# Eight-core macaron block: identity matmuls removed ahead of the first transposes, all engine orders remade

**Profile.** How to read it: one execution, slowest core, us unless ns; L and a number is a source line. 1 busy time by engine, 2 the same in 40 slices (tenths; PEclk the granted TensorE clock), 3 DMA queues, 4 the chain that set the end, 5 groups by cost and what they waited for, 6 DMA issues and landing times.

```text
span 186.9 us, 3962 instructions; the slowest of 8 cores (181.8 to 186.9 us)
## 1 busy us (share of the span) xinstructions
PE 170.4 (91%) x1546; PEld 136.7 (73%) x1546; DVE 127.3 (68%) x243; ACT 98.8 (53%) x177; POOL 56.4 (30%) x106
## 2 busy tenths in 40 slices
PE   6789999999799993987799999999999998799993
PEld 6657888997689992773366667566766776799993
DVE  0586659238785754389989998989988448574440
ACT  3154997009663113240276675849678975651740
POOL 7512598934213450024445010101006150013000
PEclk9957999999999999699889999999999999699999
DMA  6899200590025568587441445500211000000101
GB/s 129 251 339 317 87 4 0 62 49 0 2 84 201 156 156 178 153 241 226 130 126 33 127 118 150 139 1 28 61 59 32 32 28 4 0 0 0 60 0 56
DMA packets 21452, 17.84 MB, mean 95 GB/s; under 512 B 2137, under 2 KB 20922, under 8 KB 21434
## 3 DMA queue, kind: packets, MB, share of 16 engines
q1 hardware_dynamic: 20130, 17.05, 31.6%
q0 software_dynamic: 1088, 0.49, 4.6%
q10 hardware_dynamic: 216, 0.05, 0.1%
HBM read 11.87 MB, written 6.16 MB: 96 GB/s over the span
## 4 chain that ended last, share of the span: by engine, by line
PE 63%; DVE 17%; DMA 7%; POOL 3%; ACT 3%; SPq 3%; issue 2%; ACTq 0%; DVEq 0%; POOLq 0%
PE ring L822 25%; PE ring L949 9%; PE pv_ps L996 8%; PE bank L977 8%; PE bank L822 6%; DMA q_st<-q_pairs_d 3%; DMA x<-in_x 3%; DVE nmax L766 3%; SPq L418 2%; PE bank L980 2%; DVE pmax L768 2%; DVE res L742 2%; DMA q_pairs_d<-q_parts 2%; DVE xn L697 2%; PE ring L953 2%
## 5 line engine op out<-in xcount | busy, mean ns | idle before, releaser
L822 PE MATMUL ring<-xt,w 128*128 128x512 f32 (+1 forms) x192 | 39.5, 364 | 2.2 <-DVE num L801 1.8
L647 ACT ACTIVATE behind_h<-bank 128x1024 f32<-128x1024 f32 (+3 forms) x48 | 36.7, 809 | 8.5 <-PE bank L980 6.9
L822 PEld LDWEIGHTS ring<-xt,w 128*128 128x128 f32 x192 | 32.1, 208 | 7.9 <-DVE num L801 2.0
L768 DVE TENSOR_REDUCE pmax<-ring 128x1 f32<-128x512 f32 (+1 forms) x56 | 34.9, 682 | 2.6 <-PE ring L949 2.2
L949 PE MATMUL ring<-k_st,q_st 104*128 104x512 bf16 (+1 forms) x96 | 29.2, 356 | 5.0 <-DMA q_st<-q_pairs_d 2.5
L713 DVE TENSOR_TENSOR h<-g,h 128x512 fp32r<-128x512 f32 (+1 forms) x32 | 21.0, 679 | 10.6 <-ACT h L592 10.5
L977 PE MATMUL bank<-q_st,k_st 107*128 107x256 bf16 (+3 forms) x192 | 27.1, 249 | 0.2
L602 ACT ACTIVATE g<-ring,b_sb 128x512 f32<-128x512 f32 (+1 forms) x32 | 18.6, 582 | 11.3 <-PE ring L822 8.0
L822 PEld LDWEIGHTS bank<-w,h 128*128 128x128 f32 x192 | 23.1, 188 | 0.3
L822 PE MATMUL bank<-w,h 128*128 128x256 f32 x192 | 23.3, 280 | 0.0
L977 PEld LDWEIGHTS bank<-q_st,k_st 107*128 107x128 bf16 x192 | 17.5, 99 | 6.1 <-ACT behind_h L647 1.8
(11 more groups left out here) (100 smaller groups left out, 238.9 us busy)
## 6 DMA issues: line engine op xcount, KB each, us to landing
k_st<-k_pairs_d SPq DMA_DIRECT2D x8, 384.0 KB, 4.4
k_pairs_d<-k_parts SPq DMA_DIRECT2D x4, 384.0 KB, 2.8
q_st<-q_pairs_d SPq DMA_DIRECT2D x8, 192.0 KB, 3.6
x<-in_x SPq DMA_DIRECT2D x4, 256.0 KB, 5.5
stage<-in_w1t SPq DMA_DIRECT2D x4, 256.0 KB, 6.3
stage<-in_w2t SPq DMA_DIRECT2D x2, 512.0 KB, 8.9
k_pairs_d<-k_parts SPq DMA_DIRECT2D x4, 256.0 KB, 2.2
o_d<-o_sb SPq DMA_DIRECT2D x7, 128.0 KB, 2.5
```

What stands on the lines that cost most here:

```text
L647: nc.scalar.activation(probs[u % PROBS_RING][:, :, 0:w], st_ps[u % 2][:, :, 0:w], ACT.Exp, scale=SCALE).then_inc(exp_done, 1)
L768: nc.vector.tensor_reduce(pmax[:, grp, hs, i - 2, piece], src, axis=AX.X, op=ALU.max).then_inc(max_done, 1)
L822: done = nc.tensor.matmul(out, w(pw), acts(pa), start=first and n == 0, stop=last and n == len(PASSES) - 1)
```

**Timings so far.**

| | before |
|---|---|
| time, median of 3 runs | 190.52 us (188.61 to 191.13) |
| profiled execution: its time | 188.76 us |
| profiled execution: span of the slowest core | 186.9 us (cores 181.8 to 186.9) |
| PE busy | 170.4 us, 91% |
| DVE busy | 127.3 us, 68% |
| ACT busy | 98.8 us, 53% |
| POOL busy | 56.4 us, 30% |
| chain that ended last | PE 63%, DVE 17%, DMA 7% |

**Computes.**

```python
def ffn(x):                                   # 256 -> 1024 -> 256
    h = gelu(x @ proj1.T + proj1_bias, approximate=False)
    return h @ proj2.T + proj2_bias

def attn(x):                                  # 16 heads, causal, S = 1024
    q = concat([q_sem, rope(q_geo)]); k = concat([k_sem, rope(k_geo)])
    p = softmax(where(causal, q @ k.T / 4, -max)); return (p @ v) @ Wo.T

x = x + 0.5 * ffn(layernorm(x))
x = x + attn(layernorm(x))
x = x + 0.5 * ffn(layernorm(x))
```

**Modification.**

`WARM` goes from 14 to 0, so the identity matmuls in line 1019 are gone. All five lists are made anew: the steps are the same, their places differ. TensorE's `sums` steps stand in 17 unbroken runs where there were 21; VectorE makes the low half of the first quarter of w1 ahead of the first normalization and that of the second quarter ahead of the first transposed tiles; `constants` on GpSimd moves from the front to behind `norm 7`; `up 2 1` stands ahead of `select`, and `project 2` and `project 3` stand among the `up 2` steps.

```diff
@@ -44,7 +44,7 @@
 ROWS = len(PAIRS) * DH
 MASK_ROWS = TILES
 W1 = 4
-WARM = 14
+WARM = 0
 PAD = 32
 ROWS_S = ROWS + MASK_ROWS
 ROWS_M = ROWS_S + NPART
@@ -110,56 +110,55 @@
 
 ORDER_TEXT = {
     "pe": """
-    transpose 0-1, spread_b2, up 0 0-2, transpose 2, up 0 3-4, transpose 3, up 0 5-7, down 0 0 0, up 1 0-2,
-    down 0 0 1, down 0 1 0-1, down 0 2 0-1, down 0 3 0-1, up 1 3-5, transpose 4-5, up 1 6-7, qkv 0 0-1,
-    down 1 0 0-1, qkv 0 2-3, down 1 1 0-1, down 1 2 0-1, down 1 3 0-1, values 0 0-1, transpose 6-7, maxima 0 0-1,
-    qkv 1 0-1, values 1 0, qkv 1 2, maxima 0 2, values 1 1, maxima 0 3-5, maxima 1 0, qkv 1 3, max_rows 0,
-    maxima 1 1-5, maxima 2 0-1, scores 0, maxima 2 2-5, scores 1, maxima 3 0, sums 0, max_rows 1, maxima 3 1,
-    scores 2, maxima 3 2-3, scores 3, maxima 3 4, sums 1-2, max_rows 2, maxima 3 5, sums 3, maxima 4 0-1, scores 4,
-    maxima 4 2-3, scores 5, maxima 4 4, scores 6, maxima 4 5-6, scores 7-8, maxima 4 7-8, sums 4-5, max_rows 3,
-    sums 6-7, maxima 4 9-10, scores 9, maxima 4 11-12, scores 10, maxima 4 13, scores 11, sums 8, maxima 5 0,
-    scores 12, maxima 5 1, scores 13, maxima 5 2-3, sums 9, max_rows 4, sums 10-11, maxima 5 4, scores 14,
-    maxima 5 5, scores 15, maxima 5 6-7, sums 12-15, maxima 5 8, scores 16, maxima 5 9-10, scores 17, maxima 5 11,
-    scores 18, maxima 5 12-13, scores 19, maxima 6 0-1, scores 20, maxima 6 2, sums 16-18, max_rows 5, maxima 6 3-4,
-    scores 21-22, maxima 6 5-7, sums 19-21, maxima 6 8, scores 23, maxima 6 9, scores 24, maxima 6 10-11, scores 25,
-    maxima 6 12-13, scores 26, maxima 7 0, sums 22-23, maxima 7 1, scores 27-28, maxima 7 2-3, sums 24-25,
-    max_rows 6, sums 26-27, maxima 7 4, scores 29, maxima 7 5-6, scores 30, maxima 7 7, scores 31, sums 28-31,
-    maxima 7 8, scores 32, maxima 7 9-10, scores 33, maxima 7 11-12, scores 34, maxima 7 13, scores 35, sums 32,
-    scores 36-37, max_rows 7, sums 33-36, scores 38-39, sums 37-39, scores 40-41, project 0, scores 42, project 1,
-    scores 43, sums 40, scores 44-45, sums 41-42, scores 46, transpose 8, scores 47, sums 43-47, up 2 0, select,
-    up 2 1-5, project 2-3, up 2 6-7, down 2 0 0-1, transpose 9, down 2 1 0-1, up 3 0-7, down 3 0 0-1, down 3 1 0-1
+    transpose 0-1, spread_b2, up 0 0-1, transpose 2, up 0 2-4, transpose 3, up 0 5-7, down 0 0 0, up 1 0-2,
+    down 0 0 1, down 0 1 0-1, down 0 2 0-1, down 0 3 0-1, up 1 3-5, transpose 4-5, up 1 6-7, qkv 0 0-2, down 1 0 0,
+    qkv 0 3, down 1 0 1, down 1 1 0-1, down 1 2 0-1, down 1 3 0-1, values 0 0-1, transpose 6-7, maxima 0 0-1,
+    qkv 1 0-1, values 1 0-1, maxima 0 2, qkv 1 2, maxima 0 3-5, qkv 1 3, max_rows 0, maxima 1 0-5, maxima 2 0-1,
+    scores 0, maxima 2 2-3, scores 1, maxima 2 4-5, maxima 3 0, max_rows 1, scores 2, maxima 3 1, scores 3,
+    maxima 3 2-3, sums 0-3, max_rows 2, maxima 3 4-5, maxima 4 0, scores 4, maxima 4 1, scores 5, maxima 4 2-3,
+    scores 6, maxima 4 4, scores 7, maxima 4 5, scores 8, maxima 4 6-7, sums 4-7, max_rows 3, maxima 4 8-10,
+    scores 9-10, maxima 4 11-12, sums 8, maxima 4 13, scores 11, maxima 5 0-1, scores 12-13, maxima 5 2-3,
+    sums 9-10, max_rows 4, sums 11, maxima 5 4, scores 14-15, maxima 5 5-7, sums 12-15, maxima 5 8, scores 16,
+    maxima 5 9-10, scores 17, maxima 5 11, scores 18, maxima 5 12-13, scores 19, maxima 6 0-1, scores 20,
+    maxima 6 2, sums 16-19, max_rows 5, maxima 6 3-4, scores 21-22, maxima 6 5-7, sums 20-22, maxima 6 8,
+    scores 23-24, maxima 6 9-10, scores 25, maxima 6 11-12, scores 26, maxima 6 13, scores 27, sums 23,
+    maxima 7 0-1, scores 28, maxima 7 2, scores 29, maxima 7 3-4, sums 24, max_rows 6, maxima 7 5, scores 30-31,
+    maxima 7 6-8, sums 25-31, scores 32, maxima 7 9-10, scores 33, maxima 7 11-12, scores 34, maxima 7 13,
+    scores 35, sums 32, scores 36-37, max_rows 7, sums 33-36, scores 38-39, sums 37-39, scores 40-41, project 0-1,
+    scores 42-43, sums 40-42, scores 44-45, sums 43, transpose 8, scores 46-47, sums 44-47, up 2 0-1, select,
+    up 2 2, project 2, up 2 3-4, project 3, up 2 5-7, down 2 0 0-1, transpose 9, down 2 1 0-1, up 3 0-7,
+    down 3 0 0-1, down 3 1 0-1
     """,
     "dve": """
-    stats 0-1, norm 0-1, split_w1 0, transpose 0-1, stats 2-3, split_w1 1, norm 2-3, split_w1 2-3, up 0 1-3,
-    transpose 2, up 0 4, transpose 3, up 0 5-7, down 0 1 1, stats 4, norm 4, down 0 3 1, up 1 1, stats 5, up 1 2-3,
-    norm 5, up 1 4-5, transpose 4-5, up 1 6-7, qkv 0 0-3, down 1 1 1, stats 6, down 1 3 1, stats 7, norm 6-7,
-    transpose 6-7, maxima 0 0-1, qkv 1 0-2, maxima 0 2-5, maxima 1 0, qkv 1 3, maxima 1 1-5, maxima 2 0-5,
-    maxima 3 0-5, maxima 4 0-13, maxima 5 0-13, maxima 6 0-13, maxima 7 0-3, attention 0 0, maxima 7 4-13,
-    attention 0 1, attention 1 0, project 0-1, stats 8, norm 8, transpose 8, low_rows, tail 0-1, up 2 1-3,
-    project 2-3, up 2 4-5, stats 9, up 2 6-7, norm 9, transpose 9, down 2 0 1, down 2 1 1, up 3 1-7, down 3 0 1,
-    down 3 1 1
+    stats 0-1, split_w1 0, norm 0-1, split_w1 1, transpose 0-1, stats 2-3, norm 2-3, split_w1 2-3, up 0 1-4,
+    transpose 2-3, up 0 5-7, down 0 1 1, stats 4, down 0 3 1, stats 5, up 1 1-2, norm 4-5, up 1 3-4, transpose 4-5,
+    up 1 5-7, qkv 0 0-3, down 1 1 1, stats 6, down 1 3 1, stats 7, norm 6-7, transpose 6-7, maxima 0 0-1, qkv 1 0-1,
+    maxima 0 2, qkv 1 2, maxima 0 3-5, qkv 1 3, maxima 1 0-5, maxima 2 0-5, maxima 3 0-5, maxima 4 0-13,
+    maxima 5 0-13, maxima 6 0-13, maxima 7 0-7, attention 0 0, maxima 7 8-13, attention 0 1, attention 1 0,
+    project 0-1, stats 8, norm 8, transpose 8, low_rows, tail 0-1, project 2, up 2 1-3, project 3, up 2 4, stats 9,
+    up 2 5-7, norm 9, transpose 9, down 2 0 1, down 2 1 1, up 3 1-7, down 3 0 1, down 3 1 1
     """,
     "act": """
-    split_w1 0, transpose 0-1, split_w1 1-3, up 0 0, spread_b2, up 0 1, weight 4, transpose 2, up 0 2-3, weight 5-6,
-    up 0 4-5, transpose 3, up 0 6, weight 7-8, up 0 7, up 1 0-5, transpose 4-5, up 1 6-7, qkv 0 0, parts 0 0,
-    qkv 0 1-2, parts 0 1-2, qkv 0 3, parts 0 3, values 0 0, transpose 6, values 0 1, transpose 7, qkv 1 0,
-    parts 1 0, values 1 0, qkv 1 1-2, values 1 1, parts 1 1, qkv 1 3, parts 1 2, max_rows 0, parts 1 3, scores 0-1,
-    max_rows 1, scores 2-3, max_rows 2, sums 3, scores 4-8, max_rows 3, sums 7, scores 9-13, max_rows 4, sums 11,
-    scores 14-15, sums 15, scores 16-20, max_rows 5, scores 21-26, sums 23, scores 27-28, max_rows 6, scores 29-31,
-    sums 31, scores 32-36, max_rows 7, attention 0 0, scores 37-39, attention 0 1, attention 1 0, sums 39,
-    scores 40-45, transpose 8, scores 46-47, sums 47, up 2 0, tail 0-1, up 2 1-7, transpose 9, up 3 0-7
+    split_w1 0-1, transpose 0-1, split_w1 2-3, spread_b2, up 0 0-1, weight 4, transpose 2, up 0 2-3, weight 5,
+    transpose 3, up 0 4, weight 6, up 0 5, weight 7, up 0 6, weight 8, up 0 7, up 1 0-4, transpose 4-5, up 1 5-7,
+    qkv 0 0, parts 0 0, qkv 0 1-2, parts 0 1-2, qkv 0 3, parts 0 3, values 0 0-1, transpose 6-7, qkv 1 0, parts 1 0,
+    values 1 0, qkv 1 1, values 1 1, qkv 1 2, parts 1 1, qkv 1 3, max_rows 0, parts 1 2-3, scores 0-1, max_rows 1,
+    scores 2-3, sums 3, max_rows 2, scores 4-8, max_rows 3, sums 7, scores 9-13, max_rows 4, sums 11, scores 14-15,
+    sums 15, scores 16-20, max_rows 5, scores 21-27, sums 23, scores 28-29, max_rows 6, scores 30-31, sums 31,
+    scores 32-36, max_rows 7, attention 0 0, scores 37-39, attention 0 1, attention 1 0, sums 39, scores 40-45,
+    transpose 8, scores 46-47, sums 47, up 2 0-1, tail 0-1, up 2 2-7, transpose 9, up 3 0-7
     """,
     "pool": """
-    constants, norm 0-3, weight 4-8, mask_rows, base 0-1, norm 4-5, base 2, parts 0 0-3, base 3, norm 6-7,
-    parts 1 0-1, split_max 0, parts 1 2-3, split_max 1, own_rows 0, split_max 2, own_rows 1, picks, split_max 3-7,
+    norm 0-3, weight 4-8, mask_rows, base 0-2, norm 4-5, base 3, parts 0 0-3, norm 6-7, constants, parts 1 0-1,
+    split_max 0, parts 1 2-3, split_max 1, own_rows 0, split_max 2-3, own_rows 1, split_max 4-7, picks,
     attention 0 0-1, norm 8, base 8, norm 9, base 9
     """,
     "sp": """
     keep 0 0 0-2, keep 0 1 0-2, keep 0 2 0-2, keep 0 3 0-2, load_keys 0 0, load_queries 0 0, load_keys 0 1-3,
-    keep 1 0 0, load_queries 0 1-2, keep 1 0 1-2, keep 1 1 0-1, load_queries 0 3, keep 1 1 2, keep 1 2 0-2,
-    keep 1 3 0-2, load_keys 1 0, load_queries 1 0, sums 3, load_queries 1 1, load_keys 1 1, sums 7, gather 0,
-    load_keys 1 2, sums 11, load_queries 1 2-3, load_keys 1 3, gather 1, sums 15, sums 23, gather 2-3, sums 31,
-    gather 4-5, sums 39, gather 6, store 0-1
+    load_queries 0 1-2, keep 1 0 0-2, keep 1 1 0-2, keep 1 2 0-1, load_queries 0 3, keep 1 2 2, keep 1 3 0-2,
+    load_keys 1 0, load_queries 1 0, sums 3, load_queries 1 1-2, load_keys 1 1, sums 7, gather 0, load_keys 1 2,
+    sums 11, sums 15, gather 1-2, load_keys 1 3, gather 3, load_queries 1 3, sums 23, sums 31, gather 4-5, sums 39,
+    gather 6, store 0-1
     """,
 }
 
```

**Predicted.** The prediction took TensorE, busy for 91% of the span, to bound the kernel. Its terms summed as 0.9 - 0.8 - 0.5 = -0.4 us, giving about 190.1 us, within 186.8 and 193.2.

**Outcome.** The kernel now needs 1.2% less time.

The changed kernel took 188.33 us (median of 20 runs, 186.59 to 191.08) against 191.08 us before (20 runs, 188.61 to 193.5). The ratio is 0.9878, with a 95% interval of 0.9848 to 0.9909: faster by 1.2%. The forecast, 190.1 us within 186.8 and 193.2, held the time; the gain is larger than the 0.4 us of its sum.

A forecast was written before the change was run, and what follows sets the result against it.

The forecast's parts named there:

- Without them ... 0.8 us more at half speed, 0.4 us lost: At the start: without identity matmuls the clock stays low from the first transposes to about 17.5 us, costing 0.4 us.
- the start, 0.5 us later: At the start: VectorE makes two low halves of w1 earlier, so the first hidden layer begins about 0.5 us later.
- the longer runs of probability matmuls (17 where there were 21), -0.8 us: In attention: four runs of probability matmuls fewer, each worth 0.21 us, together 0.8 us gained, most of it counting.
- the end, -0.5 us: At the end: a projection set into the wait behind the selection, against one more hidden step ahead, nets minus 0.5 us.
- Plus 0.9 us for the start and the clock: At the start: 0.4 us lost to the low clock and the first hidden layer 0.5 us later, together plus 0.9 us.
- The rival, a clock that stays low to 26 us: At the start: without identity matmuls the clock stays low to 26 us, losing about 4.5 us, 195 us; slower had 0.14.

**Why the prediction held the time, and which step failed.**

**The main cause.** The kernel became faster because its slowest core came nearer to the mean, and the one part of the change shown on all eight cores to do that by itself is that the 14 identity matmuls are gone. With them alone taken out, and every order left as it was, it took 187.72 us against 189.11 us, ratio 0.9925 (0.9892 to 0.9958). The time is that of the slowest of eight cores, and that is what moved: with them out alone the mean core stayed (184.25 and 184.1 us), while the standard deviation of the cores' spans fell from 1.79 to 1.33 us and the median of the slowest core from 186.55 to 185.9 us. In the whole change, on another chip, the ratio was 0.9937 (0.9899 to 0.9974), the mean core went from 183.8 to 183.6 us, the slowest from 187.0 to 185.45 us, the standard deviation from 2.07 to 1.20 us. That the identity matmuls carry the whole gain is not shown: with them put back the changed kernel had 0.9967 (0.9913 to 1.0022), which allows no gain as well as the whole one; the new order at the end, a projection set into the wait behind `select`, is a rival that is not ruled out (below); and the first measurement, 0.9878, showed a larger gain than any part alone.

**The step that failed: "Without them ... 0.8 us more at half speed, 0.4 us lost".** The prediction booked the identity matmuls as a help whose loss costs 0.4 us, and read that from one core. Nothing was lost there. The first hidden layer and the down products behind it took as long without them: 19.69 us before and 19.66 us after, mean of eight cores, up to the second block of down products, and 19.68 us with the identity matmuls alone taken out. They had raised the clock in their own course (at 4.8 to 7.3 us) but it fell again at 9.0 to 12.1 us, behind the gaps, and came back only at 15.1 to 19.9 us: a low stretch of 3.4 us on two cores, 6.8 us on four and 10.2 us on two. Without them all cores are at half speed until 16.1 to 19.7 us. The Trainium skill, "TensorE: Matmul & The Clock Gate", section "Part 1: The HAM clock gate", says that the low level is the default, that activity lifts it, and that the point where it changes varies by ±500 ns, with where the first matmul falls in a free-running period. The trace agrees that the point varies, and shows more: the identity matmuls began at 1.69 us on every core, and the rise came at 4.8 to 7.3 us.

How the spread of the spans falls with the identity matmuls stays open. From the landing of the second tile of x to that second block the cores took 24.2 to 26.1 us before and 25.1 to 26.1 us after: the cores that had been ahead there lost their lead, the others lost nothing. But in the new orders this range is the same with the identity matmuls put back (25.1 to 26.4 us) as without them (25.1 to 26.4 us, old end, same chip), and the core with the longest span before was not the last there (25.3 us). In the profiled pair the spread arose later: from that block to the end the cores took 150.3 to 154.9 us before and 149.9 to 150.7 us after. The three slowest before (185.9 to 186.9 us) are the three that were at half clock again at 160 us, behind the wait at `select`, and the slowest of them was so at 75 us too.

**Right in size: the start, 0.5 us later.** From the landing of the second tile of x to the first hidden product it took 5.89 us instead of 5.42 us. The prediction put all of it down to VectorE's new order; 0.2 us of it came with the absence of the identity matmuls, for with them alone taken out it took 5.60 us. The rest of the shift on core 0, where that product began 2.8 us later, was a later landing of that tile.

**Right in size, but not alone: the longer runs of probability matmuls (17 where there were 21), -0.8 us.** In the new orders the runs are worth what was said: cut back into 21 they made the mean core slower by 1.0 us, 184.6 against 183.6 us, and took the ratio from 0.9937 to 1.0003. Gathered alone in the kernel before they cost: 192.24 us against 190.81 us, as VectorE stood idle for 1.79 us behind a run of 2.59 us that began with one bank of scores made ahead. And the attention stretch as a whole grew from 46.1 to 47.05 us, so against the kernel before nothing of the 0.8 us came out there. The clock around 90 us was at half for 6.8 us on all eight cores, where seven of eight had 3.4 us before, but that explains little: the eighth, with 6.8 us, took 46.3 us before, the seven 46.0 to 46.2 us. What else made the stretch longer was not isolated.

**Right, and larger: the end, -0.5 us.** From the last probability matmul to the end it took 30.8 us instead of 31.8 us, and 0.6 us less also against the five cores that had kept their clock there. The idle time of TensorE behind `select` was split. Before, core 0 and core 1 (start, duration, last the idle time ahead):

```profile
159.88 3.93 PE L822 MATMUL ring<-xt,w 128*128 128x256 f32 x18 [1.82 <-DVE num L801]
...
156.45 2.45 PE L822 MATMUL ring<-xt,w 128*128 128x256 f32 x18 [1.85 <-DVE num L801]
```

and in the changed kernel, core 0:

```profile
159.60 0.97 PE L821 MATMUL ring<-wo,att 128*128 128x256 f32 x6 [1.21 <-DVE att L803]
160.93 1.74 PE L821 MATMUL ring<-xt,w 128*128 128x256 f32 x12 [0.35 <-DVE num L800]
```

The same eighteen matmuls took 3.93 us on the core whose clock fell and 2.45 us on the one where it did not, after the same wait. How much of the time the end carries is not settled. Put alone into the kernel before, it made the mean of four cores 1.4 us faster (183.1 against 184.5 us; 0.5 to 2.4 us by resampling the executions; the other four had stretches at a clock of 0.81). With the old end put back the changed kernel still had a ratio of 0.9940 (0.9894 to 0.9987), as if the end were not needed; yet over the same executions its slowest core stood at 186.35 us against 186.55 us in the kernel before, and in a run of it on the chip of those four cores their mean was that of the kernel before (184.6 against 184.5 us).

**So the sum was right only in its sign.** Plus 0.9 us for the start and the clock should have been plus 0.5 us for the start; minus 0.5 us for the end was minus 1.0 us; minus 0.8 us for the runs came out as plus 0.95 us for the attention stretch. Two terms were not in it: minus 0.8 us between the second block of down products and the first maxima (40.3 us before, 39.5 us after), and the slowest core drawing nearer to the mean, 0.9 us in the profiled pair. That the time came near the forecast is in part luck, as these cancel. The orders together (all but the identity matmuls) gave no gain in time that these runs can show: with the identity matmuls back the mean core was 1.0 us faster than before, 183.2 against 184.25 us, but the slowest core lay 2.6 us above the mean, against 1.9 us in the changed kernel and 1.8 us with the identity matmuls alone taken out. The rival, a clock that stays low to 26 us, did not come: it rose by 19.7 us on every core.

**What to carry to other kernels.**

Where the metric is the slowest of several cores, read the list of cores first, and ask of a change what it does to their spread; a mean that stays (184.25 and 184.1 us) can hide a gain of 0.75%. A warm-up that ends in front of a gap should be tried without: here the kernel was faster without it, ratio 0.9925. Long runs on one engine should be tried with the buffers of the engine that lives on its other output filled ahead of the run: here they were worth 1.0 us so, and gathered alone they cost.

**What the runs showed of the hardware.**

- The granted clock fell on some cores and not on others after the same idle time. With one wait of 1.8 us behind `select`, 21 of 48 cores in six kernels were at half clock for 3.4 us next; with that wait split into 1.2 and 0.35 us by one projection, 3 of 40 in five kernels.
- A core's span goes with its mean granted clock. In 27 executions of the kernel before, cores at 0.99 took 179.9 us on average, at 0.981 181.9 us, at 0.972 183.7 us, at 0.963 185.5 us and at 0.945 186.2 us.
- On the four cores, in all traces, where TensorE waited 2.4 us or more for the first queries (2.4 to 3.3 us), the clock went to half at 74 to 76 us, about when the wait ended, for 3.4 or 6.8 us. Two more cores had this after shorter waits (1.4 and 1.95 us), and one with a wait of 2.0 us had not.
- A profile's clock column can show 1.00 ahead of its first recorded change while the matmuls run at half speed: 5.17 us for twelve, against 4.45 us for eighteen behind the rise, both on core 0 of the changed kernel.
